# Second layer norm of the query stage on ScalarE, and its transposes moved

### What is the reference?

```python
xn = layernorm(x)                                  # (4, 8192, 1024)
# s: a linear attention block with its MLP
h   = layernorm(xn)
q,k = elu(h @ Wq.T) + 1, elu(h @ Wk.T) + 1;  v = h @ Wv.T      # 16 heads of 64
kv, ksum = einsum("nd,ne->de", k, v), sum_n(k)     # over all 8192 tokens
z   = 1 / (q . ksum + 1e-6)
y   = xn + ((q @ kv) * z) @ proj.T + proj_b
s   = y + gelu(layernorm(y) @ fc1.T + b1) @ fc2.T + b2
# g: shared experts plus top 2 of 16 routed experts
g   = silu(moe(xn))
out = x + s * g
```

### Which lines change?

The norm of a tile, (y1 - mean) x rstd, was one DVE instruction (`ln2_norm`), with rstd from ACT. Now DVE writes -mean behind the statistics, and ACT computes rstd, the product -mean x rstd, and then the norm itself as an activation with scale and bias (`norm2`). Of a group's four transposes, those of tiles 0 and 1 stand behind the output products of tiles 2 and 3, and those of tiles 2 and 3 behind projections 1 and 3 of the next turn; before, tile 0 stood behind all products and tiles 1, 2, 3 behind projections 1, 3, 5. ACT's copies follow them. On DVE the finish of projection 7 moves from before `fnorm` 5 to after `fnorm` 6.

```diff
--- before.py
+++ after.py
@@ -226,6 +226,7 @@
     f2b = Z.alloc("f2b_s", [128, D], F32)
     stB = Z.alloc("stB", [128, 24], F32)
     mvB = Z.alloc("mvB", [128, 4], F32)
+    nbB = Z.alloc("nbB", [128, 4], F32)
     rsB = Z.alloc("rsB", [128, 2], F32)
     Z = region(46, 70)
     h2T = Z.alloc("h2T", [128, NCH * 512], BF16)
@@ -665,8 +666,8 @@
             for o in range(NCH):
                 if g + 1 < NG:
                     q_mm(g + 1, o)
-                if g and o in (1, 3, 5):
-                    t2(4 * (g - 1) + 1 + o // 2)
+                if g and o in (1, 3):
+                    t2(4 * (g - 1) + 2 + o // 2)
                 if o >= 2:
                     zb(g, o - 2)
             zb(g, 6)
@@ -683,9 +684,10 @@
                                         kvp3[:, c, h * 512:(h + 1) * 512],
                                         start=c == 0, stop=c == NCH - 1)
                     last.then_inc(b_p, 1)
-            t2(4 * g)
-        for k in (1, 2, 3):
-            t2(NO - 4 + k)
+                if k >= 2:
+                    t2(i - 2)
+        t2(NO - 2)
+        t2(NO - 1)
 
         for g in range(NG):
             if g:
@@ -1100,16 +1102,9 @@
                 v.wait_ge(b_y1, 2 * i + h + 1)
                 last = v.bn_stats(st[:, h * 6:(h + 1) * 6], y1[:, h * 512:(h + 1) * 512])
             own.then(last)
-            v.bn_aggr(mv, st).then_inc(b_mv, 1)
-
-        def ln2_norm(i):
-            y1, mv = y1B[i % 2].ap(), mvB.ap()[:, (i % 2) * 2:(i % 2) * 2 + 2]
-            v.wait_ge(b_rs, i + 1)
-            v.wait_ge(b_mv, i + 1)
-            if i >= 4:
-                v.wait_ge(b_t, i - 3)
-            v.tensor_scalar(h2B[i % 4].ap(), y1, mv[:, 0:1], rsB.ap()[:, i % 2:i % 2 + 1],
-                            op0=ALU.subtract, op1=ALU.mult).then_inc(b_h2, 1)
+            own.then(v.bn_aggr(mv, st))
+            v.tensor_scalar(nbB.ap()[:, i % 2:i % 2 + 1], mv[:, 0:1], -1.0, None,
+                            op0=ALU.mult).then_inc(b_mv, 1)
 
         v.wait_ge(r_d, NJ)
         own.then(v.memset(z2.ap(), 0.0))
@@ -1123,18 +1118,16 @@
                 if not last:
                     if o == 1:
                         zsplit(g)
-                    q_fin(g + 1, o)
-                if o == 0 and g:
-                    ln2_norm(4 * g - 1)
-                if o >= 2:
+                    if o < 7:
+                        q_fin(g + 1, o)
+                if 2 <= o < 7:
                     fnorm(g, o - 2)
-            fnorm(g, 6)
-            fnorm(g, 7)
+            for c in (5, 6, 7):
+                fnorm(g, c)
+                if c == 6 and not last:
+                    q_fin(g + 1, 7)
             for k in range(4):
                 ln2(4 * g + k)
-                if k:
-                    ln2_norm(4 * g + k - 1)
-        ln2_norm(NO - 1)
 
         for n in range(NO):
             i = sub_of(n)
@@ -1296,14 +1289,19 @@
             if half:
                 last.then_inc(b_te, 1)
 
-        def rstd2(i):
-            rs = rsB.ap()[:, i % 2:i % 2 + 1]
+        def norm2(i):
+            j = i % 2
+            rs, nb = rsB.ap()[:, j:j + 1], nbB.ap()[:, 2 + j:3 + j]
             s.wait_ge(b_mv, i + 1)
             if i >= 2:
                 s.wait_ge(b_h2, i - 1)
-            own.then(s.activation(rs, mvB.ap()[:, (i % 2) * 2 + 1:(i % 2) * 2 + 2], AF.Ln,
-                                  bias=cc("eln")))
-            s.activation(rs, rs, AF.Exp, scale=-0.5).then_inc(b_rs, 1)
+            own.then(s.activation(rs, mvB.ap()[:, j * 2 + 1:j * 2 + 2], AF.Ln, bias=cc("eln")))
+            own.then(s.activation(rs, rs, AF.Exp, scale=-0.5))
+            own.then(s.activation(nb, nbB.ap()[:, j:j + 1], AF.Identity, scale=rs))
+            if i >= 4:
+                s.wait_ge(b_t, i - 3)
+            s.activation(h2B[i % 4].ap(), y1B[j].ap(), AF.Identity, scale=rs,
+                         bias=nb).then_inc(b_h2, 1)
 
         for o in range(NCH):
             q_exp(0, o)
@@ -1317,16 +1315,17 @@
                 if g + 1 < NG:
                     q_exp(g + 1, o)
                 if g and o == 0:
-                    rstd2(4 * g - 1)
-                if g and 1 <= o <= 6:
-                    tev2(4 * (g - 1) + 1 + (o - 1) // 2, (o - 1) % 2)
+                    norm2(4 * g - 1)
+                if g and 1 <= o <= 4:
+                    tev2(4 * (g - 1) + 2 + (o - 1) // 2, (o - 1) % 2)
             for k in range(4):
                 if k:
-                    rstd2(4 * g + k - 1)
-            tev2(4 * g, 0)
-            tev2(4 * g, 1)
-        rstd2(NO - 1)
-        for k in (1, 2, 3):
+                    norm2(4 * g + k - 1)
+                if k >= 2:
+                    tev2(4 * g + k - 2, 0)
+                    tev2(4 * g + k - 2, 1)
+        norm2(NO - 1)
+        for k in (2, 3):
             tev2(NO - 4 + k, 0)
             tev2(NO - 4 + k, 1)
```

### Where does the old version spend its time?

The page is one execution under the profiler, slowest core; times in us unless marked ns, Lnnn a source line. Parts: engine busy times, 40 slices in busy tenths (PEclk is TensorE's granted clock), DMA queues, the critical chain, the costliest instruction groups (busy, mean ns, idle before and its releaser), DMA issues.

```text
span 2657.2 us, 36033 instructions; the slowest of 8 cores (2627.7 to 2657.2 us)
## 1 busy us (share of the span) xinstructions
PE 2350.8 (88%) x12122; PEld 1107.8 (42%) x12359; DVE 1098.6 (41%) x1754; ACT 806.8 (30%) x1384; POOL 466.8 (18%) x394
## 2 busy tenths in 40 slices
PE   4998989998988999896358888779999999999998
PEld 1544544554444444443123333334444444444444
DVE  3565567874322322222127777732240322403224
ACT  1554444552222222221124353442313223132230
POOL 0000000002333332233112443420010100101000
PEclk9999999999999999998679999889999999999999
DMA  8998855224767777678962332472231322313222
GB/s 147 163 178 166 154 127 110 79 66 167 272 219 237 258 256 239 222 241 273 193 180 61 95 96 86 105 170 78 73 116 43 127 72 71 119 40 127 73 71 80
DMA packets 97842, 375.41 MB, mean 141 GB/s; under 512 B 11968, under 2 KB 11968, under 8 KB 83968
## 3 DMA queue, kind: packets, MB, share of 16 engines
q0 software_dynamic: 37472, 218.42, 33.3%
q1 hardware_dynamic: 60192, 154.67, 17.3%
HBM read 359.71 MB, written 95.16 MB: 171 GB/s over the span
## 4 chain that ended last, share of the span: by engine, by line
PE 72%; DMA 12%; DVE 7%; issue 5%; ACT 3%; POOL 1%; DVEq 0%; ACTq 0%; POOLq 0%; SPq 0%
PE ps L702 17%; PE ps L717 17%; PE ps L433 11%; PE ps L421 10%; DMA xsR<-xn_dr,tidS 5%; DMA xA<-x 5%; PE ps L544 4%; PE ps L588 4%; PE ps L682 4%; PE ps L426 3%; PE ps L515 2%; ACT h2T L1293 2%; DMA wv_b<-wvT 1%; DVE h2B L1111 1%; PE ps L461 1%
## 5 line engine op out<-in xcount | busy, mean ns | idle before, releaser
L702 PE MATMUL ps<-h2T,xnT 128*128 128x512 bf16 x2007 | 442.4, 380 | 5.6 <-ACT h2T L1293 3.2
L717 PE MATMUL ps<-fc2q,gel 128*128 128x512 bf16 x2007 | 441.0, 379 | 2.1
L702 PEld LDWEIGHTS ps<-h2T,xnT 128*128 128x128 bf16 x2048 | 200.5, 98 | 246.1 <-issue 5.3
L717 PEld LDWEIGHTS ps<-fc2q,gel 128*128 128x128 bf16 x2048 | 200.2, 98 | 241.9
L1340 ACT ACTIVATE gel<-ps,cf_s 128x512 bf16<-128x512 f32 x256 | 175.8, 687 | 310.5 <-PE ps L702 310.5
L1465 POOL DMA_INDIRECT ygD<-ys_dr,posi x64 | 68.8, 1074 | 807.1 <-DVE tD L1147 712.5
L1151 DVE SCALAR_TENSOR_TENSOR tD<-sD,tD 128x1024 f32<-128x1024 f32 x32 | 39.2, 1225 | 412.6 <-ACT sD L1345 412.6
L544 PE MATMUL ps<-wt,xsT 128*128 128x512 bf16 x612 | 158.3, 404 | 1.9 <-issue 0.9
L1374 POOL DMA_INDIRECT wt<-wt_dr,widx x79 | 74.3, 941 | 480.9 <-PE ps L515 464.3
L682 PE MATMUL ps<-kvp,fqn 128*128 128x512 bf16 x500 | 131.6, 425 | 22.4 <-DVE y1B L1097 20.6
L1241 ACT ACTIVATE sgR<-ps 128x256 bf16<-128x256 f32 x79 | 30.2, 383 | 382.5 <-PE ps L544 382.5
(11 more groups left out here) (183 smaller groups left out, 3035.6 us busy)
## 6 DMA issues: line engine op xcount, KB each, us to landing
xA<-x SPq DMA_DIRECT2D x64, 512.0 KB, 9.8
wt_dr<-wr POOLq DMA_DIRECT2D x16, 1536.0 KB, 20.8
ys_dr<-ysR SPq DMA_DIRECT2D x79, 256.0 KB, 3.3
xD<-x SPq DMA_DIRECT2D x32, 512.0 KB, 6.2
out<-xD SPq DMA_DIRECT2D x32, 512.0 KB, 2.6
xn_dr<-xtok SPq DMA_DIRECT2D x32, 256.0 KB, 20.5
sh_dr<-shC SPq DMA_DIRECT2D x32, 256.0 KB, 6.1
xnB<-xn_dr SPq DMA_DIRECT2D x32, 256.0 KB, 3.1
```

The source lines that it names most:

```text
L702: last = t.matmul(pf(o % 4), fc13[:, c, o * 128:(o + 1) * 128], _t3(h2T.ap(), 512)[:, c, :], start=c == 0, stop=c == NCH - 1)
L717: last = t.matmul(pf(bank + h), gel.ap()[:, o * 512 + k * 128: o * 512 + (k + 1) * 128], fc2q[o // 8].ap()[:, (o % 8) * 1024 + h * 512: (o ...
```

### What were the times without the change?

| what | value |
|---|---|
| median of 3 runs (lowest, highest) | 2680.93 us (2657.35, 3017.44) |
| the profiled execution's own time | 2659.05 us |
| its span, slowest of 8 cores (fastest) | 2657.2 us (2627.7) |
| busy in the span: PE, DVE, ACT, POOL | 88%, 41%, 30%, 18% |
| query stage (about 1395 to 1740 us): PE busy in 1600 to 1650 us | 40.93 of 50 us, granted clock 0.91 |
| the same in 1700 to 1735 us | 22.70 of 35 us, granted clock 0.76 |

### Did it help?

The edit saved 1.3% of the run time.

The changed kernel took 2623.45 us (median of 10 runs, 2618.46 to 2648.25) against 2656.19 us before (median of 10 runs); the ratio is 0.9873, 95% interval 0.9834 to 0.9913, so 33 us or 1.3% faster. The profiled execution took 2627.31 us, its slowest core 2625.8 us.

A forecast was written before the change was run, and what follows sets the result against it. TensorE was taken to do most of the query stage's work but often wait. Gains of 10, 5, 8, 2 and 3 us, less 6, gave 22 us off 2659: 2637 us, range 2608 to 2668.

The forecast's parts named there:

- Half of the wait for y1 goes (10 us): Query stage, before the output products: of TensorE's 20.6 us wait for DVE's y1 add, half goes, gaining 10 us.
- A quarter of the wait for fq goes (5 us): Query stage, before the projections: a quarter of TensorE's 18.3 us wait for DVE's fq goes, gaining 5 us.
- the rival way: Group starts: ACT's norm and copy before z logarithm and first exp hold TensorE 4 us longer in eight groups; 2681 us.
- Half of the wait for fqn goes (8 us): Query stage, before the z broadcasts: half of TensorE's 16.1 us wait for fqn goes, gaining 8 us.
- The tail wins 2 us: End of the query stage: one transpose and copy fewer in sequence, gaining 2 us.
- The clock wins 3 us: TensorE in the query stage: fewer drops of the clock may add 3 us to the gain.
- The small new instruction on DVE takes back 6 us, if it waits for POOL: DVE's list: the new 128x1 instruction costs 6 us if it waits for POOL as the norm did.

### Why was the prediction right in sum and wrong in its terms?

The forecast was 2637 us, 22 us faster, range 2608 to 2668. The time was 2623.45 us, 33 us faster (ratio 0.9873), inside the range and the right way; the gain was undersized by a third. The sum owes its place in the range partly to luck: its terms were off in both directions, by up to 10 us. In what follows, waits are TensorE's in the query stage, in the mean of eight cores: for y1, DVE's residual add ahead of the output products; for fq, the finished projections; for fqn, the slices multiplied by z; and for ACT's copies of the transposes. The stage is from DVE's first finish of a projection to the first product of the MLP.

**The main cause.** Two gains of about equal size make up the 30.7 us by which the query stage shrank (382.5 to 351.8). One is the smallest edit of the diff, which the title does not name: the finish of projection 7 behind the multiplication of slice 6 on DVE. Alone it took 16.4 us off the stage and 16 off the kernel (ratio 0.9940, 0.9912 to 0.9967); taken out of the changed kernel it cost 16.8. It shortens the wait for fqn, 16.1 to 5.0 us, of which 2.7 come back ahead of the output products, and the products behind it run faster, so TensorE's busy time falls from 300.0 to 294.3 us. The other is worth 14.3 us more and can be had in either of two ways: with the norm on ACT (14.9 alone, 29.7 with the moved finish) or nearly with the transposes in their new places (10.5 alone, 27.3 with the moved finish). The norm on ACT ends the wait for y1 (20.6 to 0.5 us alone); the new places shorten the wait for ACT's copies (14.6 to 4.5 us alone). Each is worth little on top of the other and the moved finish: the norm 3.4 us and the transposes 1.0 us of stage, by one profiled execution each, and the time of the kernel with the old places of the transposes, 2621.13 us, is not to be told from that of the changed kernel.

**Half of the wait for y1 goes (10 us): missed low.** With the norm off DVE all of it went, 20.6 to 0.3 us. The y1 adds and the statistics alone keep pace with TensorE's products. They have a new wait of their own, 19.5 us for POOL's bias adds (xpB) on the core shown, where before DVE waited almost only for the products (41.1 us); TensorE's 0.3 us show that it does not reach the products:

```profile
L1099 DVE TENSOR_TENSOR y1B<-xpB,ps 128x512 f32<-128x512 f32 x64 | 43.3, 686 | 43.6 <-PE ps L683 21.0 <-POOL xpB L1433 19.5 <-issue 2.9
```

**A quarter of the wait for fq goes (5 us): wrong in sign.** The prediction held the norm on DVE to be what delays the next group's first fq. The wait rose from 16.9 to 21.4 us, and the transposes' wait for ACT's copies, which the sum left out, rose from 14.6 to 19.3. The norm's move does it: the norm alone on ACT raised the wait for fq to 21.2 us, the transposes alone left it at 16.9. The norm on ACT also takes 1.24 us a tile where the prediction had 1.05. ACT's own list in one group of the changed kernel shows how: start, length, instruction.

```profile
1595.52 2.90 ACT L1286 ACTIVATE h2T<-ps,cf_s 128x128 bf16<-128x128 bf16 x8 [1.89 <-DMA h_dr<-h2T]
...
1599.71 1.24 ACT L1303 ACTIVATE h2B<-y1B,nbB,rsB 128x1024 bf16<-128x1024 f32 x1
1600.85 2.88 ACT L1286 ACTIVATE h2T<-ps,cf_s 128x128 bf16<-128x128 bf16 x8
1603.59 0.66 ACT L1312 ACTIVATE zf<-ps,cf_s 16x512 f32<-16x512 f32 x1
...
1604.88 0.66 ACT L1278 ACTIVATE eB<-ps,bq 128x512 bf16<-128x512 f32 x1
...
1606.56 1.24 ACT L1303 ACTIVATE h2B<-y1B,nbB,rsB 128x1024 bf16<-128x1024 f32 x1
1607.70 0.67 ACT L1278 ACTIVATE eB<-ps,bq 128x512 bf16<-128x512 f32 x1
```

TensorE in the same stretch:

```profile
1598.56 0.61 PE L427 MATMUL ps<-cb_s,h2B 128*128 128x128 bf16 x8 [2.40 <-ACT h2T L1286]
1599.10 2.95 PE L422 MATMUL ps<-fq,ksmat 128*16 128x512 bf16 x8
...
1608.74 2.35 PE L422 MATMUL ps<-xnT,wq_b 128*128 128x512 bf16 x8 [2.11 <-DVE fq L1068]
```

A copy, a norm, another copy and the two instructions of the z logarithm stand ahead of the first exp, which starts at 1604.88 us. This is the rival way that the prediction named, ACT holding TensorE at a group's start; it was real, but cost some 9 us in the stage (4.5 + 4.7) and not 32. It is also why the norm and the new places of the transposes do not add: with those places, putting the norm on ACT takes away a wait of 21.6 us for DVE's norm and brings 15.7 us more for ACT's copies and 4.9 for fq (19.3 against 3.6, and 21.4 against 16.5; with the moved finish in both). The prediction wrote each tile's copies as 8 x 0.463 us and some 3 us; the product is 3.7, but the copies overlap, and 91.5 us for 248 of them before the change do give 3.0 a tile.

**Half of the wait for fqn goes (8 us): right.** It fell by 10.8 us, 16.1 to 5.3, less the 2.6 that the output products now wait. The mechanism was as argued, and the kernel with that finish alone moved confirms it (5.0). A wait that the sum left out, the z broadcasts' for z itself, fell too, from 8.0 to 4.4 us.

**The tail wins 2 us: about right.** From the start of the last group's output products to the first fc1 product it was 35.3 us before and 31.9 after; with the transposes alone in the new places it was 33.0, so they give 2.3. But in the groups between, the new places cost a little once the norm is on ACT and the finish moved, 41.6 against 41.0 us a group, and this takes the gain of the tail back.

**The clock wins 3 us: mis-sized by a factor of three.** The stage ran at half the clock for 64 us before and 41 after, by length and granted clock. Halves of these differ by 11 us, which is a bound, since a part was idle time; TensorE's busy time for the same products fell by 8.8 us (300.0 to 291.2). With the finish moved alone the time at half clock fell from 64 to 49 us and the busy time by 5.7. A wait of 1.8 us cost more than 1.8 us, since products behind it ran at half speed: before, the first nine products behind it took 3.53 us, with the move the first seven took 1.68. TensorE's timeline before the change at such a place, and the granted clock (third number from the end) in two stretches behind it:

```profile
1646.63 0.37 PE L650 MATMUL ps<-z,cb_s 48*128 48x512 bf16 x1 [1.78 <-DVE fqn L1085]
...
1646.93 3.53 PE L682 MATMUL ps<-kvp,fqn 128*128 128x512 bf16 x9
```

```profile
1646.93:1647.90 0.97, 0.97 (x5) 0.57 (x6) 0.84 (x2) 0.00 (x0) 0.00 (x0) 1.00 0.00 0
1648.12:1651.10 2.98, 2.98 (x7) 1.06 (x7) 0.69 (x1) 0.00 (x0) 0.00 (x0) 0.50 0.00 0
```

The Trainium skill's page "TensorE: Matmul & The Clock Gate", Part 1, says that the slow clock is the default and that activity lifts it; the trace agrees. The first four products behind the wait still started 0.21 to 0.23 us apart, the next eight 0.43 us apart at a granted clock of 0.50, and those after them, with TensorE busy all the while, 0.21 us apart again.

**The small new instruction on DVE takes back 6 us, if it waits for POOL: it did not wait.** It took 0.15 us every time, 4.9 us of DVE's list in all, and the wait for y1 behind it is 0.3 us, so no cost of it is seen. Minimum, median and maximum in ns of the old norm on DVE, then of the new product of the mean and of the norm on ACT:

```profile
L1111 DVE TENSOR_SCALAR h2B<-y1B,mvB,rsB x32: 803/1814/3462, 1426.5 to 1754.3; 128x1024 bf16<-128x1024 f32 x32
```

```profile
L1106 DVE TENSOR_SCALAR nbB<-mvB x32: 152/153/155, 1422.3 to 1722.4; 128x1 f32<-128x1 f32 x32
```

```profile
L1303 ACT ACTIVATE h2B<-y1B,nbB,rsB x32: 1239/1240/1243, 1423.6 to 1724.4; 128x1024 bf16<-128x1024 f32 x32
```

The waits add up to 22.9 us less (y1 20.3, fqn 10.8 less 2.6, z 3.6, against 4.5 more for fq and 4.7 for the copies), and the clock adds 8.8, near the stage's 30.7. The terms sized too small (y1, clock) or that cost where nothing was lost (the small instruction) outweigh those that went the other way (fq, copies); that is why the sum came out low by 11 us and still in its range.

### What carries over to other kernels?

Try the order of short instructions before moving work between engines: look for a wait just ahead of a long run of matmuls, since in this kernel it was paid twice, as idle time (10.7 us) and as half clock (5.7 us). When work moves to another engine, add what its list will hold up, at the place where TensorE waits for that engine; here 9.2 of the 20.3 us won on DVE were given back on ACT. A wait that vanishes from one row may stand before the neighbouring instruction: add up the waits of an engine, and test parts in pairs, since two parts of a change can be two ways to the same gain.

### What did the runs show of the hardware?

- The fp32 norm with one tensor operand took 0.80 to 3.46 us on DVE, longest while POOL worked on its adds (on the core shown, 0.80 to 1.05 in the six that met no POOL add, 0.81 to 3.46 with a median of 1.95 in the 26 that did), and 1.24 us on ACT with a spread of 4 ns. DVE's adds with a PSUM operand (0.69 us) and its statistics (0.68) kept their length beside POOL. The Trainium skill's page "GPSIMD Engine Reference", Specifications, says that POOL shares its SBUF interfaces with DVE, with contention for DVE instructions in a mode that uses two ports or with two SBUF inputs; the norm's spread fits this if the norm ran in such a mode, which no run here shows.
- An instruction of the same kind on one column took 152 to 155 ns in all 32 cases, and one of them, at 1590.96 us, stood inside a POOL add that ran from 1590.52 to 1592.87. It was not expected that its size would keep it free; the runs do not tell why.
- An ACT activation of 128x1024 with scale and bias from per-partition columns took 1.24 us where the tanh of the MLP, with a constant scale and no bias, takes 1.05.
